# Three unused SBUF gaps that move the operands of the LoRA product and of the first layer by 32 and 192 bytes

## The diff under test

Three tiles that nothing reads or writes are allocated: 32 bytes per partition ahead of x_in, 192 bytes ahead of mixed_b_hi, and 32 bytes ahead of w0_hi. No instruction is added, removed or moved. By the sizes of the tiles (taken to the next multiple of 32 bytes), the start addresses modulo 256 become: x_in, x_hi and x_lo 32 (were 0); a_hi and a_lo 128 (were 96); mixed_b_hi and mixed_b_lo 64 (were 96); base and w0 64 (were 96). From w0_hi on, all tiles have moved by 256 bytes and keep their place modulo 256, among them x1, the expert weights and the hidden tiles. The moving operand minus the stationary one, modulo 256, goes from 0 to 192 for mixed B and A, and from 160 to 192 for x and W0.

```diff
@@ -77,16 +77,19 @@
+        sb("x_offset", [P, 8])
         x_in = sb("x_in", [P, ITEMS * IC])
         x_hi, x_lo = sb("x_hi", [P, ITEMS * IC], F32R), sb("x_lo", [P, ITEMS * IC], F32R)
         small_in = sb("small_in", [P, B_AT + H])
         bias, mix = small_in[:, BIAS_AT:MIX_AT], sb("mix", [P, B])
         a_raw, b_raw = small_in[:, A_AT:B_AT], small_in[:, B_AT:B_AT + H]
         a_hi, a_lo = sb("a_hi", [P, H], F32R), sb("a_lo", [P, H], F32R)
+        sb("mixed_b_offset", [P, 48])
         mixed_b_hi, mixed_b_lo = sb("mixed_b_hi", [P, 2 * H], F32R), sb("mixed_b_lo", [P, 2 * H], F32R)
         base = sb("base", [P, KH * H])
         w0 = sb("w0", [P, 2, KH * H])
         mixed_b = w0[:, 0, :]
+        sb("w0_offset", [P, 8])
         w0_hi, w0_lo = sb("w0_hi", [P, 2, KH * H], F32R), sb("w0_lo", [P, 2, KH * H], F32R)
```

## The program it belongs to

```
# x: (8, 256, 256); w = cond_8: (8, 8); As: (8, 16, 256); Bs: (8, 256, 16)
out  = einsum('btc,oc->bto', x, W_base) + b_base
h    = einsum('btc,erc->bter', x, As)
lora = einsum('bter,eor,be->bto', h, Bs, w)
x = x + out + 2.0 * lora
# a mixture of experts: 8 experts, the best 2 of each item, and a shared one
mlp(x, g, u, d) = (gelu_tanh(x @ g) * (x @ u)) @ d          # 256 -> 1024 -> 256
x = x + sum over e of dense_w[:, e] * mlp(x, g[e], u[e], d[e]) + mlp(x, shared)
```

## Baseline

| what | value |
|---|---|
| median of 3 runs | 428.86 us (428.12 to 429.2) |
| profiled execution, its own time | 428.0 us |
| its span in the profile | 426.2 us |
| PE (matmuls) busy | 419.2 us, 98% of the span, 3646 matmuls |
| DVE busy | 282.6 us, 66% |
| ACT busy | 229.9 us, 54% |
| PE's share of the chain that ended last | 97% |
| granted TensorE clock | 0.999 |

### One profiled run, no edit

One profiled execution on the slowest core, in us unless ns is written; L12 is line 12 of the kernel. 1 busy time (PEld: TensorE's weight loads), 2 busy tenths in 40 slices (PEclk: granted clock), 3 DMA queues, 4 the chain that ended last, 5 costly groups with the idle time before them and its releaser, 6 DMA issues.

```text
span 426.2 us, 9098 instructions
## 1 busy us (share of the span) xinstructions
PE 419.2 (98%) x3646; PEld 416.9 (98%) x3646; DVE 282.6 (66%) x369; ACT 229.9 (54%) x302; POOL 4.9 (1%) x9
## 2 busy tenths in 40 slices
PE   8899999999999999999999999999999999999996
PEld 7899999999999999999999999999999999999996
DVE  6899684886667576476567847568565666665643
ACT  5686473575556445465445745356545545555441
POOL 2100000000000000000000000000000000000000
PEclk9999999999999999999999999999999999999999
DMA  4875552374544443234544324423434543342001
GB/s 158 313 246 179 185 186 63 123 268 154 187 132 148 143 149 103 70 126 150 198 149 142 132 84 139 149 75 110 146 116 149 197 150 113 115 142 77 2 2 49
DMA packets 14086, 58.79 MB, mean 138 GB/s; under 512 B 1376, under 2 KB 3680, under 8 KB 14048
## 3 DMA queue, kind: packets, MB, share of 16 engines
q1 hardware_dynamic: 14048, 58.24, 39.7%
HBM read 56.14 MB, written 2.10 MB: 137 GB/s over the span
## 4 chain that ended last, share of the span: by engine, by line
PE 97%; DVE 1%; DMA 1%; issue 0%
PE gate_ps L527 10%; PE out_ps L527 10%; PE up_ps L527 10%; PE gate_ps L528 10%; PE up_ps L528 10%; PE out_ps L528 10%; PE out_ps L529 10%; PE gate_ps L529 10%; PE up_ps L529 10%; PE l_ps L527 1%; PE l_ps L528 1%; PE l_ps L529 1%; PE out_ps L654 1%; DMA small_in<-small 1%; DVE x L421 0%; DVE y L446 0%
## 5 line engine op out<-in xcount | busy, mean ns | idle before, releaser
L388 DVE TENSOR_TENSOR w_lo<-w_raw,w_hi 128x1536 fp32r<-128x1536 f32 x64 | 112.2, 1754 | 4.8 <-ACT w_hi L290 4.7
L297 ACT ACTIVATE gelu<-gate_ps 128x512 f32<-128x512 f32 x96 | 57.2, 596 | 95.9 <-PE gate_ps L529 95.9
L290 ACT ACTIVATE w_hi<-w_raw 128x1536 fp32r<-128x1536 f32 x64 | 94.8, 1481 | 0.0
L309 ACT ACTIVATE hid_hi<-hid 128x512 fp32r<-128x512 f32 x96 | 60.7, 632 | 61.7 <-DVE hid L457 42.2
L460 DVE SCALAR_TENSOR_TENSOR hid<-gelu,route_w,up_ps 128x512 f32<-128x512 f32 x64 | 47.7, 746 | 68.7 <-PE up_ps L529 43.6
L388 DVE TENSOR_TENSOR hid_lo<-hid,hid_hi 128x512 fp32r<-128x512 f32 x96 | 66.0, 688 | 19.0 <-ACT hid_hi L309 19.0
L527 PE MATMUL gate_ps<-x_hi,w_lo 128*128 128x256 f32 x256 | 71.0, 277 | 0.0
L528 PE MATMUL gate_ps<-x_lo,w_hi 128*128 128x256 f32 x256 | 70.9, 277 | 0.0
L529 PE MATMUL gate_ps<-x_hi,w_hi 128*128 128x256 f32 x256 | 70.9, 277 | 0.0
L527 PE MATMUL up_ps<-x_hi,w_lo 128*128 128x256 f32 x256 | 70.9, 277 | 0.0
L528 PE MATMUL up_ps<-x_lo,w_hi 128*128 128x256 f32 x256 | 70.9, 277 | 0.0
(11 more groups left out here) (78 smaller groups left out, 819.8 us busy)
## 6 DMA issues: line engine op xcount, KB each, us to landing
w_raw<-experts SPq DMA_DIRECT2D x64, 768.0 KB, 4.4
s_raw<-shared SPq DMA_DIRECT2D x8, 384.0 KB, 3.7
x_in<-x SPq DMA_DIRECT2D x4, 512.0 KB, 5.1
outT<-y SPq DMA_DIRECT2D x8, 256.0 KB, 2.7
small_in<-small SPq DMA_DIRECT2D x1, 293.0 KB, 3.0
base<-base_wT SPq DMA_DIRECT2D x1, 256.0 KB, 4.3
```

Of the source, the lines that this page charges most:

```text
L290: nc.scalar.activation(w_hi[:, r % SPLIT, :], w_raw[:, r % RAW, :], ACT.Copy).then_inc(w_hi_done, 1)
L297: nc.scalar.activation(gelu[:, s % 2, :], gate_ps[s % 2][:], ACT.Gelu_apprx_tanh) \
L309: nc.scalar.activation(hid_hi[:, s % HB, :], hid[:, s % 2, :], ACT.Copy).then_inc(hid_hi_done, 1)
L388: return nc.vector.tensor_tensor(out, value, hi.bitcast(F32), ALU.subtract)
```

## On the chip

Change in run time: +2.7%.

The change makes the kernel slower. It takes 440.39 us (median of 6 runs, 438.96 to 441.07) where the kernel before took 429.0 us beside it (428.12 to 429.27): the ratio is 1.0272, with a 95% interval of 1.0259 to 1.0285.

A forecast was written before the change was run, and what follows sets the result against it. TensorE was taken as the bound; at most 0.28 us from LoRA and 0.45 us from layer 0, together 0.73 us, were taken as 0.65 us, giving 428.2 us, range 427.5 to 429.0.

The forecast's parts named there:

- What bounds the kernel: Whole kernel: TensorE bounds it, matmuls being 97% of the chain that ended last, and PE never rests mid-run.
- That nearly all matmuls stay as they are: Expert and shared products: operands stay 192 bytes apart, so their pace stays 114.2 ns from start to start.
- That the LoRA product and layer 0 give back up to 0.73 us: 48 LoRA matmuls give back at most 0.28 us, 96 of layer 0 at most 0.45 us; 0.65 us taken.
- The rival that was named: Kernel start: small_in landing half as long again adds 1.5 us, giving 429.7 us; chance of slower 0.04.

## Review

### Why the prediction was wrong

**The main cause.** In these runs a stream of matmuls with 192 bytes between the moving and the stationary operand (modulo 256) has two paces, 113.3 and 117.8 ns from start to start, at the same full clock. Behind the LoRA product and layer 0 the pace depends on what ran ahead, and it then holds for as long as the stream runs on. The kernel before left layer 0, at 160 bytes, in the fast pace each time: 1105 matmuls in the 125 us from 285 us on. With layer 0 at 192 bytes the stream behind it is slow in all three later pairs: 1064 matmuls in the same window. That hits 2688 expert and shared matmuls, which the change does not touch, for 4.45 ns each: 12.0 us, and the span grew by 12.0 us. Moving x and W0 alone gave 438.41 us, and moving mixed B and A alone gave 428.6 us against 428.44 us of the kernel before. In the changed kernel, 36 extra matmuls at 160 bytes behind layer 0 brought the time from 440.39 to 430.35 us; the same 36 at 192 bytes gave 443.36 us.

**What bounds the kernel: right.** The prediction had TensorE as the bound, with a matmul stream that never rests. PE is 98% of the chain after the change, and what each of its matmuls takes decides the time.

**That nearly all matmuls stay as they are: wrong, and the step that failed.** The prediction took 114.2 ns, a mean over 100 us, as the fixed pace of the expert and shared products, because their operands keep their distance. It was the mean of two paces: in the kernel before, 18 us between LoRA and layer 0 held 155 matmuls (116 ns each by count), and 72 us behind layer 0 held 638 (113 ns). Two windows, one on either side of layer 0, would have shown that identical products ran at two speeds, and so that the 96 matmuls of layer 0 might do more than take their own time. The runs showed in its place that moving layer 0 alone changes the pace of the products behind it, at a cost of 10 us.

**That the LoRA product and layer 0 give back up to 0.73 us: did not show in the time.** The prediction read 120.0 ns at distance 0 and 118.9 ns at 160, and took 114.2 ns for both at 192. The 118.9 ns came from the first pair; in the later pairs layer 0 at 160 bytes took 117.3 ns. At 192 bytes it took 118.0 ns in one later pair of the changed kernel and 114.3 ns in the other two, and even there the gate products behind it were slow, at 117.8 ns. With mixed B and A alone at 192 the LoRA matmuls of the later pairs took 118.2 ns (119.7 before), not 114.2, and the ratio was 1.0006 (0.9995 to 1.0017), no gain that can be measured. The excess of layer 0 at 160 bytes was not a cost to remove: it went with the sequence behind which the whole stream was fast.

**The rival that was named: did not come about.** The prediction's way to a slower kernel was a slower landing of small_in, the first load, at its new address. It landed in 2.9 us, as long as before (3.0 us), and moving every tile by 256 bytes left the time at 428.64 us against 428.44 us.

**A page beside it.** The Trainium skill's page "SBUF — State Buffer", section "Who interferes with whom", gives TensorE two independent read ports, one for the moving operand and one for the weight load, and says that PE never waits on anyone. Whoever concludes from it that the addresses of the two operands make no difference to the time finds otherwise here: with 0 bytes between them the LoRA matmuls came 120.0 ns apart, and identical gate matmuls at 192 bytes came 113.3 or 117.8 ns apart. The measurement decides.

**What stays open.** The runs show the paces, the arrangement that brings the fast one, and that both hold; they do not show what in the chip makes them. Only the distances 0, 160 and 192 were run, so whether it is the remainder by 256 that counts was not tested. The place of one operand alone does not explain the result: layer 0 at 160 bytes had x at 0 and W0 at 96 (modulo 256, counted as with the change), the extra matmuls at 160 had x at 32 and A at 128, and those at 192, which brought no fast pace, had x at 32 and W0 at 96. In all nine passes of layer 0 at 160 bytes in the later pairs (three each in the kernel before, with all tiles moved by 256 bytes, and with mixed B and A alone moved) the stream came in slow and left fast; none came in fast, so whether 160 bytes would keep a fast stream fast was not seen. In all nine such passes at 192 bytes with no matmuls at 160 behind them (the changed kernel, x and W0 alone moved, and the changed kernel with 36 extra matmuls at 192) the gate products behind were slow.

No simple rule holds for the rest. The LoRA product at 0 bytes turned a fast stream slow in the kernel before; with x and W0 alone moved it turned a slow one fast twice and left a fast one fast once. At 192 bytes in the changed kernel it took in a slow stream three times, and behind it the stream was fast once and slow twice. The first stretch, up to the first of these LoRA products, begins after a wait of 1.7 us for VectorE: its 20 us from 20 us on held 172 matmuls in the changed kernel and 179 in both kernels with extra matmuls, although the instructions and operand addresses up to there are the same. Its pace, worth 1 us, is left unexplained.

### What to carry to other kernels

Where a kernel is bound by an unbroken matmul stream, count the matmuls in windows on either side of every short odd block before changing that block: if identical products run at two speeds, the block may set the pace of what follows, and its own extra nanoseconds are then not its price. A rule such as "all operands at the same distance" can be right for each product by itself and still lose, as here, where it took away the arrangement behind which the stream was fast. A change of addresses is worth a run with all tiles moved together, which separates addresses from distances, and a dozen dummy matmuls behind the block, which test the pace directly.

### What was not expected of the hardware

The same matmul, from the same addresses at full clock, ran at 113.3 or 117.8 ns by what ran ahead of it, and kept that pace for over 100 us without a switch. Adding 36 matmuls (4.2 us of work) made a kernel 10 us faster, and the same 36 with another stationary tile made it 3 us slower.
